# Conditional residual layer on one core: token mixing ahead of feature mixing, stores behind the last load

## The edit

With M the token mixer plus the identity, the output is M applied to (x + x W' + b + coeff * x sign). The new kernel applies M to x first: the product of x with `mixer` (identity included) gives z = x' M transposed, in the place of the transposes of x, with as many matmuls. W gets the identity added on its diagonal, so that the linear product gives z + z W'; the bias is multiplied by the column sums of M on GpSimd (`m1`). The second product, its evictions (`add_mix`) and the addition of x are gone: the signed add is a group's last step. The mixer therefore has to be ready before the first group starts, and the preparation of it is rewritten. All stores are issued behind the last load; the last group's mask comes in four loads of 0.5 MB each, its output is computed in one piece, and ScalarE's queue stores it.

```diff
-    w_v = W.rearrange("(q o) i -> o q i", o=P)
-    cw_v = weights.rearrange("(j k) c d -> (k c) j d", j=J)
+    w_v = W.rearrange("(o q) i -> o q i", q=T)
+    cw_v = weights.rearrange("n (h r) d -> (n h) r d", r=CR)
...
@@ sync
             sp.dma_start(w_in[:, :, :], w_v).then_inc(w_landed, 16)
             load_x(0)
+            load_x(1)
+            for g in range(LAST):
+                if g >= RING:
+                    sp.wait_ge(sg_done, g - RING + 1)
+                for b in range(BG):
+                    load_mask(g, b)
+                if g + 2 < G:
+                    load_x(g + 2)
-            for g in range(RING, LAST):
-                load_x(g + 1)
-                if g > RING:
-                    store(g - RING - 1)
-                sp.wait_ge(sg_done, g - RING + 1)
-                for b in range(BG):
-                    load_mask(g, b)
-            store(LAST - RING - 1)
             sp.wait_ge(sg_done, LAST - RING + 1)
             k = slot(LAST, 0)
             for n in range(2):
                 sp.dma_start(raw[:, k + 2 * n:k + 2 * n + 2, 0:2, :], tail_v[:, 2 * n:2 * n + 2, 0:2, :])\
                   .then_inc(tail01_landed[n], 16)
-            sp.dma_start(raw[:, k:k + BG, 2, :], tail_v[:, :, 2, :]).then_inc(tail2_landed, 16)
             for n in range(2):
-                sp.dma_start(raw[:, k:k + BG, 3, n * HALF:(n + 1) * HALF], tail_v[:, :, 3, n * HALF:(n + 1) * HALF])\
-                  .then_inc(tail3_landed[n], 16)
-            for g in range(LAST - RING, LAST):
-                store(g)
-            for n in range(2):
-                sp.wait_ge(y_ready, LAST + n + 1)
-                sp.dma_start(out_v[LAST, :, n * HALF:(n + 1) * HALF], xs[:, LAST, n * HALF:(n + 1) * HALF])\
-                  .then_inc(stored, 16)
+                sp.dma_start(raw[:, k + 2 * n:k + 2 * n + 2, 2:4, :], tail_v[:, 2 * n:2 * n + 2, 2:4, :])\
+                  .then_inc(tail23_landed[n], 16)
+            for g in range(LAST):
+                sp.wait_ge(y_ready, g + 1)
+                sp.dma_start(out_v[g, :, :], xs[:, g, :]).then_inc(stored, 16)
...
@@ gpsimd
+            for q in range(T):
+                diag = w_in[:, q, :].rearrange("o (p t) -> o t p", t=T)[:, q, :]
+                nc.gpsimd.tensor_tensor(diag, diag, ident[:, :], ALU.add).then_inc(w_diag, 1)
...
+                nc.gpsimd.tensor_scalar(xs[:, g, :], bias_all[:, :], m1[:, g:g + 1], None, ALU.mult)\
+                    .then_inc(mb_ready, 1)
...
@@ scalar
             act.wait_ge(tail01_landed[0], 16)
-            convert(k, 2, 0, 2, 0, D)
-            act.wait_ge(tail2_landed, 16)
-            convert(k, 2, 2, 3, 0, D)
-            for n in range(2):
-                act.wait_ge(tail3_landed[n], 16)
-                convert(k, 1, 3, 4, n * HALF, (n + 1) * HALF)
+            convert(k, 2, 0, 2)
+            act.wait_ge(tail23_landed[0], 16)
+            convert(k, 2, 2, 4)
+            act.wait_ge(tail23_landed[1], 16)
+            convert(k + 2, 1, 2, 3)
+            act.wait_ge(y_ready, G)
+            act.dma_start(out_v[LAST, :, :], xs[:, LAST, :]).then_inc(stored, 16)
...
@@ vector
-            def add_mix(n, g, bank, lo, hi):
-                dve.wait_ge(mix_done, n + 1)
-                nc.vector.tensor_tensor(xs[:, g, lo:hi], bank[:, 0:hi - lo], xs[:, g, lo:hi], ALU.add)\
-                    .then_inc(y_ready, 1)
+            def add_signed(g):
+                dve.wait_ge(base_ready, g + 1)
+                dve.wait_ge(sg_done, g + 1)
+                nc.vector.scalar_tensor_tensor(xs[:, g, :], sg[g % 2][:, :], coeff_tok[:, g:g + 1],
+                                               xs[:, g, :], ALU.mult, ALU.add).then_inc(y_ready, 1)
...
+            convert(k + 2, 2, 0, 2)
+            dve.wait_ge(tail23_landed[1], 16)
+            convert(k + 3, 1, 2, 3)
+            convert(k + 2, 2, 3, 4)
+            add_signed(LAST)
...
@@ tensor
-            def transpose_x(g):
+            def mix(g):
                 pe.wait_ge(x_landed[g], 16)
                 if g > 0:
-                    pe.wait_ge(xT_ready, g)
+                    pe.wait_ge(zT_ready, g)
                 for t in range(T):
-                    last = nc.tensor.transpose(trp[:, t, :],
-                                               xs[:, g, :].rearrange("s (p t) -> s t p", t=T)[:, t, :],
-                                               ident[:, :])
-                last.then_inc(xT_done, 1)
+                    last = nc.tensor.matmul(trp[:, t, :],
+                                            xs[:, g, :].rearrange("s (p t) -> s t p", t=T)[:, t, :],
+                                            mixer[:, g, :], start=True, stop=True)
+                last.then_inc(zT_done, 1)
...
-            def second(n, g, bank, lo, hi):
-                pe.wait_ge(x1_ready, n + 1)
-                nc.tensor.matmul(bank[:, 0:hi - lo], bd[:, g, :], xs[:, g, lo:hi], start=True, stop=True)\
-                    .then_inc(mix_done, 1)
...
+            pe.wait_ge(conv_act, 2 * LAST + 1)
+            pe.wait_ge(conv_dve, 2 * LAST + 1)
+            signed(LAST, 0)
+            signed(LAST, 1)
             pe.wait_ge(conv_act, 2 * LAST + 3)
+            pe.wait_ge(conv_dve, 2 * LAST + 2)
+            signed(LAST, 2)
             pe.wait_ge(conv_dve, 2 * LAST + 3)
+            signed(LAST, 3)
```

More of the change, by code:

```diff
@@ L33, in cond_resid_kernel @@
     G = B // BG
-    CJ = P // C
-    J = NCOND // CJ
+    CR = NCOND * C // P
+    C8 = C // CR
     LAST = G - 1
     RING = 4
-    HALF = D // 2
-    assert S == C and BG * S == P and T * P == D and J * CJ == NCOND and BG == 4 and T == 4
+    assert S == C and BG * S == P and T * P == D and NCOND * C8 == P and BG == 4 and T == 4 and C8 == 8
     x_v = x.rearrange("(g b) s d -> g (b s) d", b=BG)
@@ L101, in cond_resid_kernel @@
         ident_ready = sem("ident_ready")
-        bd_zero = sem("bd_zero")
+        lane_ready = sem("lane_ready")
+        pick_zero = sem("pick_zero")
+        mixer_zero = sem("mixer_zero")
         ones_ready = sem("ones_ready")
-        kq_ready = sem("kq_ready")
-        setup_step = sem("setup_step")
-        cc_ready = sem("cc_ready")
+        kq_step = sem("kq_step")
+        id8_ready = sem("id8_ready")
+        blocks_ready = sem("blocks_ready")
+        pick_ready = sem("pick_ready")
+        cond_step = sem("cond_step")
+        cond_spread = sem("cond_spread")
+        coeff_spread = sem("coeff_spread")
         bias_spread = sem("bias_spread")
-        cc_spread = sem("cc_spread")
-        bias_ready = sem("bias_ready")
         hit_ready = sem("hit_ready")
         coeff_step = sem("coeff_step")
-        cwT_ready = sem("cwT_ready")
-        sel_ready = sem("sel_ready")
+        bias_ready = sem("bias_ready")
+        sel_dve = sem("sel_dve")
+        sel_pool = sem("sel_pool")
+        w_diag = sem("w_diag")
         wsel_done = sem("wsel_done")
-        bd_ready = sem("bd_ready")
+        wsel_ready = sem("wsel_ready")
+        mixer_ready = sem("mixer_ready")
+        m1_done = sem("m1_done")
+        m1_ready = sem("m1_ready")
         wT_done = sem("wT_done")
@@ L118, in cond_resid_kernel @@
         wT_dve = sem("wT_dve")
-        xT_done = sem("xT_done")
-        xT_ready = sem("xT_ready")
-        xb_ready = sem("xb_ready")
+        zT_done = sem("zT_done")
+        zT_ready = sem("zT_ready")
+        mb_ready = sem("mb_ready")
         lin_done = sem("lin_done")
@@ L133, in slot, with signs @@
             return BG * (g % RING) + b
-        def signs(first, n, t0, t1, lo, hi):
-            return raw[:, first:first + n, t0:t1, lo:hi].bitcast(F32)
+        def signs(first, n, t0, t1):
+            return raw[:, first:first + n, t0:t1, :].bitcast(F32)
         block = ctx.enter_context(nc.Block())
@@ L195, in _ @@
                                     base=0, pattern=[[-1, P]], channel_multiplier=1).then_inc(ident_ready, 1)
[L196 to L214, removed]
-            pool.wait_ge(bias_ready, 1)
[L216 to L220, removed]
+            nc.gpsimd.memset(pick[:, :, :], 0.0).then_inc(pick_zero, 1)
+            nc.gpsimd.memset(mixer[:, :, :], 0.0).then_inc(mixer_zero, 1)
+            pool.wait_ge(pick_ready, CR)
+            pool.wait_ge(hit_ready, 1)
+            r = CR - 1
+            nc.gpsimd.tensor_tensor(
+                sel[:, r, :, :, :],
+                pick[:, r, :].unsqueeze(1).unsqueeze(1).to_broadcast([P, BG, G, C]),
+                hit[:, :, :].rearrange("p g b -> p b g").unsqueeze(3).to_broadcast([P, BG, G, C]),
+                ALU.mult).then_inc(sel_pool, 1)
+            pool.wait_ge(ident_ready, 1)
+            pool.wait_ge(w_landed, 16)
+            for q in range(T):
+                diag = w_in[:, q, :].rearrange("o (p t) -> o t p", t=T)[:, q, :]
+                nc.gpsimd.tensor_tensor(diag, diag, ident[:, :], ALU.add).then_inc(w_diag, 1)
+            pool.wait_ge(bias_ready, 1)
+            pool.wait_ge(m1_ready, 1)
+            for g in range(G):
```

(128 more changed lines are left out.)

143 lines of the change are left out of this document (50 added, 93 removed).

## What the kernel has to compute

```python
# x (32,32,512), coeff (32,), cond (32,), mask (32,512,512) int32, W (512,512), b (512,), weights (16,32,32)
output = jnp.einsum('bsi,oi->bso', x, W) + b
sign   = (2 * mask - 1).astype(x.dtype)
diff   = jnp.einsum('bsi,bio->bso', x, sign)
x = x + (output + diff * coeff[:, None, None])          # feature mixing
x = x + jnp.einsum('bct,bcd->bdt', x, weights[cond])    # token mixing inside a sequence
```

## Where the time went without the edit

| what | value |
| --- | --- |
| median of 3 runs | 103.06 us (103.0 to 103.27) |
| profiled execution: own time / span | 103.07 us / 101.3 us |
| PE busy | 81.8 us (81%) |
| DVE, ACT, POOL busy | 49.0, 36.6, 19.5 us |
| bytes moved | 38.93 MB, mean 384 GB/s over the span |
| chain that ended last | DMA 35%, PE 32%, SyncE's queue 15%, VectorE 12% |
| 1 MB mask loads, issue to landing, median | 22.4 us |
| signed add of a whole group, 128x512 (L306) | 0.75 us |

### Profiler output for the unedited kernel

How to read it: one execution, slowest core, us unless ns; L and a number is a source line. 1 busy time by engine, 2 the same in 40 slices (tenths; PEclk the granted TensorE clock), 3 DMA queues, 4 the chain that set the end, 5 groups by cost and what they waited for, 6 DMA issues and landing times.

```text
span 101.3 us, 1166 instructions
## 1 busy us (share of the span) xinstructions
PE 81.8 (81%) x454; PEld 34.3 (34%) x454; DVE 49.0 (48%) x68; ACT 36.6 (36%) x29; POOL 19.5 (19%) x19
## 2 busy tenths in 40 slices
PE   0179801999979899989989998999899898958670
PEld 0127701346423442343334324423433342314220
DVE  5032005002791695098249608932962687075541
ACT  1402310005970492078029405550907270514300
POOL 6068099005000310050013005000500310000000
PEclk9999995569999999999999999999999999999998
DMA  0999999999999999999999999999999999999921
GB/s 28 363 392 422 361 422 429 432 418 424 409 422 430 418 416 419 418 421 418 413 418 434 424 410 415 421 424 411 418 436 418 418 409 423 393 381 362 348 89 52
DMA packets 9675, 38.93 MB, mean 384 GB/s; under 512 B 1350, under 2 KB 2630, under 8 KB 6087
## 3 DMA queue, kind: packets, MB, share of 16 engines
q1 hardware_dynamic: 9136, 38.80, 94.5%
q10 hardware_dynamic: 534, 0.07, 0.4%
HBM read 36.77 MB, written 2.10 MB: 384 GB/s over the span
## 4 chain that ended last, share of the span: by engine, by line
DMA 35%; PE 32%; SPq 15%; DVE 12%; issue 2%; ACT 1%; ACTq 1%; DVEq 0%
DMA raw<-in_mask_Bx4096x_ik_dram 21%; DMA cw_in<-in_L_cond_weights_dram 14%; PE lin L386 13%; PE sg L393 12%; SPq L176 6%; SPq L147 5%; DVE raw L315 5%; SPq L151 4%; DVE xs L306 3%; PE mix L401 3%; PE misc L414 2%; DVE bd L322 1%; DVE wT L297 1%; ACT raw L237 1%; PE lin L393 1%
## 5 line engine op out<-in xcount | busy, mean ns | idle before, releaser
L386 PE MATMUL lin<-wT,xT 128*128 128x512 f32 x64 | 31.2, 633 | 5.2 <-DVE wT L297 5.2
L237 ACT ACTIVATE raw<-raw 128x2048 f32<-128x2048 int32 (+2 forms) x18 | 29.9, 1692 | 13.6 <-DMA raw<-in_mask_Bx4096x_ik_dram 13.6
L393 PE MATMUL sg<-raw,xT 128*32 128x512 f32 (+1 forms) x256 | 28.0, 569 | 1.8 <-DVE raw L315 1.2
L315 DVE TENSOR_SCALAR raw<-raw 128x2048 f32<-128x2048 int32 (+2 forms) x18 | 26.8, 1492 | 2.3 <-DMA raw<-in_mask_Bx4096x_ik_dram 2.3
L209 POOL TENSOR_TENSOR xs<-xs,bias_all 128x512 f32<-128x512 f32 x8 | 10.2, 1273 | 57.5 <-PE trp L376 57.5
L386 PEld LDWEIGHTS lin<-wT,xT 128*128 128x128 f32 x64 | 12.9, 204 | 21.5 <-issue 20.0
L234 ACT ACTIVATE xT<-trp 128x512 f32<-128x512 f32 x8 | 4.8, 597 | 36.3 <-PE trp L376 36.3
L306 DVE SCALAR_TENSOR_TENSOR xs<-sg,coeff_tok,xs 128x512 f32<-128x512 f32 (+1 forms) x8 | 5.7, 717 | 22.0 <-PE sg L393 22.0
L393 PEld LDWEIGHTS sg<-raw,xT 128*32 128x32 f32 x256 | 7.8, 109 | 21.3 <-issue 17.4
L401 PE MATMUL mix<-xs,bd 128*128 128x512 f32 (+1 forms) x16 | 8.4, 605 | 3.8 <-DVE xs L306 3.8
L302 DVE TENSOR_TENSOR xs<-lin,xs 128x512 f32<-128x512 f32 x8 | 5.5, 690 | 10.2 <-PE lin L386 10.2
(11 more groups left out here) (35 smaller groups left out, 22.6 us busy)
## 6 DMA issues: line engine op xcount, KB each, us to landing
raw<-in_mask_Bx4096x_ik_dram SPq DMA_DIRECT2D x31, 1024.0 KB, 22.4
xs<-in_x_dram SPq DMA_DIRECT2D x8, 256.0 KB, 22.3
out_dram<-xs SPq DMA_DIRECT2D x7, 256.0 KB, 8.6
w_in<-in_L_cond_W_dram SPq DMA_DIRECT2D x1, 1024.0 KB, 5.5
raw<-in_mask_Bx4096x_ik_dram SPq DMA_DIRECT2D x2, 512.0 KB, 16.5
out_dram<-xs SPq DMA_DIRECT2D x2, 128.0 KB, 1.7
cw_in<-in_L_cond_weights_dram ACTq DMA_DIRECT2D x1, 64.0 KB, 14.0
cond_row<-in_itok_B_dram ACTq DMA_DIRECT2D x1, 0.1 KB
```

What stands on the lines that cost most here:

```text
L237: nc.scalar.activation(signs(first, n, t0, t1, lo, hi), raw[:, first:first + n, t0:t1, lo:hi], ACT.Copy, bias=-1.0, scale=2.0).then_inc(co ...
L315: nc.vector.tensor_scalar(signs(first, n, t0, t1, lo, hi), raw[:, first:first + n, t0:t1, lo:hi], 2.0, -1.0, ALU.mult, ALU.add).then_inc(c ...
L386: last = nc.tensor.matmul(lin[g % 2][:, :], xT[:, g % 2, t, :], wT[:, t, :], start=(t == 0), stop=(t == T - 1))
L393: last = nc.tensor.matmul(bank[S * b:S * b + S, 0:hi - lo], xT[:, g % 2, t, S * b:S * b + S], signs(slot(g, b), 1, t, t + 1, lo, hi).rearr ...
```

## A guess before measuring

The prediction took the loads as the bound: last landing at 92.2 us plus 6.35 us behind it ends the span near 98.6 us; 1.8 us outside the span gives 100.4 us, range 98.4 to 102.4.

## Measured

Slower: a run takes 10.7% more time than it did.

The changed kernel takes 113.95 us (113.66 to 114.62, 4 runs) against 103.03 us: a ratio of 1.1065, interval 1.1017 to 1.1112. It is slower by a tenth, against a forecast of 100.4 us. (Ratios here compare undisturbed executions alone, so a ratio can differ from that of the two medians.)

A forecast was written before the change was run, and what follows sets the result against it.

The forecast's parts named there:

- the loads bound the kernel: Whole kernel: 38.93 MB must pass at near 418 GB/s, whatever the order of the products.
- the ring of four groups hid TensorE's lag: Most of the span: TensorE ran behind the loads, but the ring of four groups hid that; no size given.
- the preparation could start the first group a few microseconds later: Start: the rewritten preparation may start the first group a few microseconds earlier or later; the ring has room.
- the last landing: End of the loads: last mask bytes land at 92.2 us instead of 95.15, with all stores behind the loads.
- The second product was expected to be no more than work: Groups 0 to 6: the removed second product and its evictions were off the path that sets the end.
- what follows the landing: After the last load: conversions 1.3 us, two signed-product blocks 1.8, add 0.75, whole store about 2.5; 6.35 us in all.
- The rival that was named: End: seven stores overtake, the last load still lands at 95 us; 105 us in all; chance of slower 0.07.
- Its second half: Last blocks: TensorE, waiting for masks in gaps of over 2 us, falls to the lower clock, adding 1.8 us.

## Afterwards

### Why the prediction was wrong

**The main cause.** The changed kernel is bound by TensorE from its first linear product to its last signed product. The loads were over at 92.4 us at the latest: the last two were issued at 70.3 and 70.8 us and landed 19.5 to 21.6 us after that. The last signed product began at 103.25 us. Three things make TensorE late:

- It starts later. The first signed product begins at 35.61 us instead of 30.07, 5.5 us. The mixer must be ready before the first group, TensorE transposes W only after GpSimd has added the identity to it (done at 10.92 us), and 16 small products for the column sums stand in front of the first mixing product. With a shorter preparation alone the time fell from 113.95 to 108.99 us, 3.5 us of it by the start and 1.6 us because the last product ran at the full clock.
- Its period is longer, 10.02 us instead of 9.12. Six periods, from the first signed product to that of group 6, took 61.8 us instead of 55.3, 6.6 us more, of which 1.7 us is one linear product that ran partly at the lower clock (5.40 instead of 3.70 us).
- From group 6's signed product to the end it is 14.5 us instead of 16.0, which gives back 1.5 us; but of the 14.5, 2.2 us is a wait for VectorE and 1.6 us the lower clock behind it. With the conversion put ahead of the add on VectorE, both were gone, and the time was 111.8 us.

5.5 + 6.6 - 1.5 = 10.6 us, the difference of the spans (111.9 and 101.3).

**The step that failed.** The prediction said that the loads bound the kernel, that the ring of four groups hid TensorE's lag, and that the preparation could start the first group a few microseconds later because the ring had room. A ring gives the loads room to run ahead; it gives TensorE no room to be late. The sum had a term for the last landing and none for TensorE's own end: start plus periods. Before, the two were close. From 50 to 70 us TensorE was busy for 19.29 of 20 us, and from 85 us, when it began to wait for masks, to the last landing at 95.15 us it was idle for only 1.9 us. That was about all its slack, and it lost 12.1 us by group 6's signed product (97.44 instead of 85.33 us). It could not make this up: by an estimate from the sizes and the rate, a group's mask and x, 4.46 MB, take 10.7 us at 418 GB/s, so that TensorE gained some 1.5 us per group on the loads with a period of 9.12 us, and only 0.6 us with 10.02.

**Four transposes are not four products.** The description of the change put as many matmuls in the place of the transposes, and the prediction had no term for the exchange. The page before already tells the difference (count of instructions behind the x); the third line is the mixing product on the page after:

```profile
L386 PE MATMUL lin<-wT,xT 128*128 128x512 f32 x64 | 31.2, 633 | 5.2 <-DVE wT L297 5.2
...
L376 PE MATMUL trp<-ident,xs 128*128 128x128 f32 x32 | 5.8, 304 | 0.0
...
L403 PE MATMUL trp<-mixer,xs 128*128 128x128 f32 x64 | 16.9, 411 | 0.0
```

Eight groups of four calls are 32 calls in each line. The float32 product runs each of them twice (x64), the transpose once (x32). After, the mixing product is x64 at 128x128 and takes 2.08 us per group on the chain of waits. With plain transposes in its place, and the mixing left out, the four took 0.69 us there, a third of it; the period fell to 8.63 us and the time to 100.19 us. So the removal of the second product brought 0.5 us of period (9.12 to 8.63), and the mixing product cost 1.39 us. The Trainium skill, page "TensorE: Matmul & The Clock Gate", section "Terms", says that on trn2 the weight-load and matmul instructions "gained `transpose_mode` (4× faster for FP32)". The rows agree in direction but show less, a ratio of 3.0.

**The copy between two products.** The second product was expected to be no more than work. It also covered the copy of the transposes: without it TensorE waits 0.7 us for that copy in every group, and the linear product behind the wait takes 3.70 us on the chain, where it took 3.43 right behind the second product. With a third buffer for the transposed z, so that the mixing runs a group further ahead and the signed product covers the copy, the period fell to 8.94 us and the time to 106.39 us (four runs from 104.27 to 108.0).

**What held, and where it was luck.** The last landing was forecast for 92.2 us and came at 92.4 us at the latest in the changed kernel, at 92.3 with plain transposes and at 92.5 with all repairs. For what follows the landing 6.35 us were forecast; where the loads did set the end, with all repairs, it took 6.8 us, of which 0.9 us is the lower clock. The kernel with plain transposes took 100.19 us, close to the 100.4 given for the change, but that is in part luck: TensorE was still 75% of the chain that ended last there, and the transfers 1%. The stores behind the last load, done alone in the kernel before, bring 101.4 us (ratio 0.984), a gain of 1.7 us, where 0.79 MB take 1.9 us at 418 GB/s. Put back among the loads of the changed kernel they alter nothing (114.34 us). The rival that was named, seven stores that hold up the last load, did not occur. Its second half did: TensorE fell to the lower clock in the last blocks, but behind a wait for VectorE.

**With all of this repaired.** With the shorter preparation, the third buffer, the altered order on VectorE and the column sums off TensorE, the same algorithm takes 100.51 us, and with the last mask in finer pieces 99.97 us (ratio 0.969, interval 0.9675 to 0.9709). TensorE then waits for the loads at the end: the mixing ahead of the products need not cost time, if TensorE starts early enough and the copy is covered. Nor does it bring much. The kernel before with nothing but its stores moved takes 101.4 us, so that all repairs together are worth 0.9 us more, and with the finer pieces 1.4 us.

### What to carry to other kernels

Where two resources run side by side, forecast the end of each, start plus periods, and take the later: a buffer ring hides the lag of one only as long as it catches up before the end. Count passes and not calls when one TensorE operation replaces another (the number behind the x on the page against the calls in the code), and ask what a removed operation had been covering. A busy share that stays the same, 81% here, says nothing on whether an engine has become the bound.

### What the runs showed of the hardware beyond that

The granted clock fell in mid-loop behind waits of only 0.69 us, in a loop that was otherwise busy. The four kernels with the mixing product and the uncovered copy (the changed one, with the stores put back, with the shorter preparation alone, and with the altered order on VectorE alone) each had exactly one linear product of 5.40 us in the loop, right behind such a wait, at 72.07, 62.39, 78.62 and 64.74 us in their profiled executions; in the changed kernel the clock was 0.86 of full speed in the mean from 65.7 to 77.5 us and 1.00 from 35.7 to 65.7. Where the third buffer removed the wait, or an extra product whose result nobody reads shortened it to 0.46 us, there was none. But the kernel with plain transposes had the same waits and none in its profiled execution, so the wait alone does not explain it; what sets the moment stays open. The same holds at the end: of seven profiled kernels that waited 2.17 us for VectorE ahead of the last signed product, five ran it in 5.25 to 5.34 us, and two, with plain transposes and with the shorter preparation alone, in 3.65 and 3.64.

GpSimd's multiplication of a 128x512 tile by a scalar per partition (L221) took 2.34 us in the mean, where its addition of two such tiles took 1.27 before. The same multiplication took 1.70 us with the third buffer and 2.93 with plain transposes; no run shows what it depends on. It lay off the path.
